# Three waits of GpSimd on VectorE in the state-space and sparse-MLP stage of a two-layer kernel

**Trace summary.** The page is one execution under the profiler, slowest core; times in us unless marked ns, Lnnn a source line. Parts: engine busy times, 40 slices in busy tenths (PEclk is TensorE's granted clock), DMA queues, the critical chain, the costliest instruction groups (busy, mean ns, idle before and its releaser), DMA issues. The chain is left out here.

```text
span 761.3 us, 13583 instructions
## 1 busy us (share of the span) xinstructions
PE 684.5 (90%) x3862; PEld 558.2 (73%) x3863; DVE 605.4 (80%) x1417; ACT 429.0 (56%) x963; POOL 332.5 (44%) x495
## 2 busy tenths in 40 slices
PE   3899999699999987999999989998997779888976
PEld 2788888466666655888888878887876568677865
DVE  7389898655555547888888989887869989999996
ACT  2276666422222215656566665667539668888762
POOL 6011165301001105666666644523207637777763
PEclk9999999899999999999999999999998988999989
DMA  7344354011111104222111211011000000000000
GB/s 250 104 139 153 114 223 167 15 35 56 42 42 47 43 28 113 59 88 77 41 42 55 56 42 43 29 31 40 16 1 0 1 1 1 1 2 28 2 1 28
DMA packets 34980, 42.93 MB, mean 56 GB/s; under 512 B 4720, under 2 KB 31152, under 8 KB 33904
## 3 DMA queue, kind: packets, MB, share of 16 engines
q1 hardware_dynamic: 32336, 35.21, 14.6%
q0 software_dynamic: 2592, 7.08, 2.8%
HBM read 33.10 MB, written 9.18 MB: 56 GB/s over the span
## 5 line engine op out<-in xcount | busy, mean ns | idle before, releaser
L1452 ACT ACTIVATE sc<-sc,nmax 128x128 f32<-128x128 f32 (+3 forms) x128 | 71.4, 559 | 57.6 <-DVE nmax L1519 57.5
L807 PE MATMUL ps<-ew,xT 128*128 x184 | 84.7, 604 | 0.7 <-ACT xT L840 0.4
L2009 DVE TENSOR_TENSOR_SCAN hs<-da,ps 128x512 f32<-128x512 f32 x64 | 74.2, 1198 | 0.4 <-PE ps L1798 0.4
L1528 DVE TENSOR_SCALAR sc<-sc,rrec 128x128 f32<-128x128 f32 (+3 forms) x128 | 64.7, 505 | 4.5
L1378 PE MATMUL ps<-ident,sc 128*128 128x128 f32 x320 | 58.1, 280 | 10.0 <-DVE sc L1528 9.6
L771 POOL DMA_DIRECT2D y_scratch<-e_y x22 | 12.1, 549 | 123.6 <-DVE e_y L870 123.6
L64 POOL TENSOR_SCALAR wq_h<-wq_raw 128x256 fp32r<-128x256 f32 x48 | 19.9, 415 | 103.9 <-PE ps L59 65.7
L1445 ACT ACTIVATE pT_h<-ps 128x128 fp32r<-128x128 f32 (+3 forms) x128 | 55.2, 431 | 16.9 <-PE ps L1378 14.2
L1533 DVE TENSOR_TENSOR pT_l<-ps,pT_h 128x128 fp32r<-128x128 f32 (+3 forms) x128 | 61.6, 484 | 3.1 <-ACT pT_h L1445 0.8
L589 DVE SCALAR_TENSOR_TENSOR index<-irelu,small,index 128x128 f32<-128x128 f32 (+3 forms) x128 | 63.4, 554 | 0.8 <-ACT irelu L565 0.2
L1519 DVE CUSTOM_DVE_ANT_0 sc<-ps,index 128x128 f32<-128x128 f32 (+3 forms) x128 | 60.7, 482 | 3.3 <-PE ps L59 1.1
(11 more groups left out here) (240 smaller groups left out, 2161.8 us busy)
## 6 DMA issues: line engine op xcount, KB each, us to landing
ew<-in_L_experts SPq DMA_DIRECT2D x8, 1536.0 KB
wq_raw<-in_L_attn_wq SPq DMA_DIRECT2D x32, 128.0 KB, 2.2
wo_raw<-in_L_attn_wo SPq DMA_DIRECT2D x32, 128.0 KB, 2.2
slots_scratch<-zero_row SPq DMA_DIRECT2D x1, 2944.0 KB, 10.9
xg<-slots_scratch SPq DMA_DIRECT2D x23, 128.0 KB, 2.0
y_scratch<-e_y POOLq DMA_DIRECT2D x22, 128.0 KB, 2.0
wq_raw<-in_L_attn_wq_idx SPq DMA_DIRECT2D x16, 128.0 KB, 2.3
xg<-in_L_mlp SPq DMA_DIRECT2D x8, 256.0 KB, 2.7
```

The lines of the kernel that those rows point to most:

```text
L807: last = pe.matmul(ps[:, bank, :], xT[:, u, k, :], ewf[:, bass.ds(e * WE + (at + k * HE), HE)], start=k == 0, stop=k == KD - 1)
L1452: act.activation(pr[:, u, j, 0:width(j)], sc[:, u, j, 0:width(j)], ACT.Exp, bias=nmax[:, u, j:j + 1], scale=-1.0, accum_out=rowsum[:, u, j ...
L1528: dve.tensor_scalar(pr[:, u, j, 0:width(j)], pr[:, u, j, 0:width(j)], rrec[:, u, j:j + 1], None, ALU.mult).then_inc(pr_ready, 1)
L2009: dve.tensor_tensor_scan(hs[:, p % RH, k, :], da[:, p % RD, k, :], ps[:, DB + k, :], 0.0, ALU.mult, ALU.add).then_inc(s_scan, 1)
```

**Timings so far.**

| what | value |
|---|---|
| median of three runs | 764.42 us (761.05 to 766.5) |
| profiled execution, its span | 762.93 us, 761.3 us |
| TensorE matmul busy | 684.5 us (90%) |
| VectorE busy | 605.4 us (80%) |
| ScalarE busy | 429.0 us (56%) |
| GpSimd busy | 332.5 us (44%) |
| scans L2009 | 64, 74.2 us, mean 1198 ns |
| input scaling on GpSimd L1727 | 96, 52.1 us, mean 561 ns |
| low halves L1743 | 8, 26.4 us, mean 3296 ns |
| sum pair L2062 and its like L2064 (both 128x512) | 8 each, means 870 and 552 ns |

**Computes.**

```python
def step(h, inp):                       # L1_attn: 16 states for each of 256 channels
    dt_t, Bp_t, C_t, x_t = inp
    dA = jnp.exp(dt_t[..., None] * A)
    h = dA * h + (dt_t * x_t)[..., None] * Bp_t[:, None, :]
    y = jnp.einsum('bdn,bn->bd', h, C_t)
    return (h, y)
...
def _sparsify_2to4(h):                  # L1_ffn: keep the two largest of each four
    g = h.reshape(B, S, I // 4, 4)
    a = jnp.abs(g)
    _, idx = jax.lax.top_k(a, 2)
    pos = jnp.arange(4)
    mask = (pos == idx[..., 0:1]) | (pos == idx[..., 1:2])
    return (g * mask.astype(g.dtype)).reshape(B, S, I)
h = silu(x @ w_gate) * (x @ w_up)       # 256 -> 1024
h_sparse = _sparsify_2to4(h)
return h_sparse @ w_down
```

**Modification.** GpSimd gets three more waits. Before the low-half subtraction of tile i it waits until VectorE has done the four comparison instructions of tile i+1. In phase 2 it waits, after its scaling of inputs and before its addition of states, until the three sum instructions of tile t+1 are done; in phase 3, at the same place, until its four bound instructions are. In a tile of three phases both waits stand in the last. Nothing else differs; the last tile has no such waits.

```diff
@@ lo_parts(i)
                         pool.wait_ge(ht_cp, 4 * i + 4)
                         if i > 0:
                             pool.wait_ge(dn_ps, i)
+                        if i + 1 < NT:
+
+                            pool.wait_ge(s_cmp, 7 * (i + 1) + 4)
                         pool.tensor_tensor(hT_l, hT, hT_h.bitcast(F32),
                                            ALU.subtract).then_inc(ht_lo, 1)
@@ for p in range(NU)
                         t, phases = place_of(p)
                         if p + 2 < NU:
                             scale_inputs(p + 2)
+
+                        if 2 in phases and t + 1 < NT:
+                            pool.wait_ge(s_cmp, 7 * (t + 1) + 7)
+                        if 3 in phases and t + 1 < NT:
+                            pool.wait_ge(s_sparse, 4 * (t + 1) + 4)
                         if p > 0:
                             add_state(p - 1)
```

**Outcome.** Faster: a run takes 1.4% less time than it did.

The changed kernel takes 752.84 us (median of four, 750.45 to 755.72) against 764.16 us for the kernel before, which then had four runs too. The ratio is 0.9856 with a 95% interval of 0.9806 to 0.9905, so 1.4% faster. Each ratio in this document comes from fast runs alone (two of the ten runs without the subtraction's wait count as slow) and is not the plain quotient of the medians. The profiled executions have spans of 751.0 and 761.3 us, a difference of 10.3 us.

What follows compares the result with a forecast made beforehand. VectorE was taken to set the pace from 640 to 740 us. Stalls removed over the covered tiles gave 9.9 us at best, less 2.5 us for remaining collisions and TensorE waits: 757.0 us predicted, range 753.0 to 761.5.

Steps and rivals of the forecast that it cites:

- VectorE bounds the stage, so a stall taken from it is span: From 640 to 740 us VectorE sets the pace; a microsecond taken there shortens the span equally, until TensorE's 90% limits.
- The stalls end with a GpSimd instruction: Some VectorE sparsifier instructions stall until a GpSimd instruction ends: a sum pair 1.41 against 0.42 us, a comparison 2.83 against 0.68.
- The gain by tiles: Covered tiles: first 1.5 us, the one at 640 us 1.1, four steady ones 1.0 each, last 3.3.
- the 9.9 us called the best case: Sum of the gains over the covered tiles, before remaining collisions and new waits are taken off: 9.9 us at best.
- The deduction of 2.5 us: Taken off for remaining collisions with unguarded scalings of inputs, and for TensorE waits when VectorE gets ahead: 2.5 us.
- GpSimd can afford to be late: GpSimd's additions start up to 3 us later, but their delayed scaled inputs have some 5 us; the subtraction starts 2 us later.
- Stalls priced one group at a time: Stalls of comparisons, sums and bounds were each priced by themselves, as in the last tile: 2.1, 0.4 and 0.8 us.

**Why the prediction was right in direction and too small in size.**

The forecast was 757.0 us, 7.4 us less than before, with 753.0 as its lower end; measured were 752.8 us, 11.3 us less. The forecast had put the chance of more than 1% faster at 0.45, just below that of no more than 1% either way (0.50).

The main cause of the outcome: in the last stage, where VectorE sets the pace, its instructions with two inputs in SBUF stood still while a GpSimd instruction ran, and the three waits together take these stalls away. With the same instructions VectorE was busy 162.91 us there instead of 175.38, 12.47 us less, and the span fell by 10.3 us (761.3 to 751.0); the time went from 764.2 to 752.8 us, 1.4%. TensorE's clock doesn't explain it: where the kernel before was granted 0.975 of full speed over a run it took 759.3 to 762.8 us, and the changed kernel at 0.974 took 750.5 to 753.0.

Below, the covered tiles are the seven of the eight MLP tiles whose comparisons, sums and bounds the waits guard: a first one, one around 640 us, four steady ones from about 651 us on, and the last.

**VectorE bounds the stage, so a stall taken from it is span.** Right for the full change, not one for one. In three of the steady tiles VectorE was busy 59.72 of 59.82 us before; after the change that stretch is 2.67 us shorter, with 3.45 us less VectorE busy time in it. With the wait on the bounds alone VectorE was busy 3.5 us less and waited 4.0 us more, and no time was gained.

**The stalls end with a GpSimd instruction.** Right, and shown by cutting the GpSimd instruction up. A comparison that took 2.83 us while GpSimd's 1024-column subtraction ran takes 0.68 us where GpSimd waits for it, and 1.21 us with no wait but the subtraction cut into four. In both cases in which they met it ended 0.54 us after the GpSimd instruction that it had met, the whole subtraction or its first quarter. If the two engines slowed each other in proportion to their overlap, cutting up the same work would not have shortened it. The page "SBUF — State Buffer" of the Trainium skill, section "Who interferes with whom", says that a VectorE instruction with two SBUF inputs contends with a GpSimd instruction that reads SBUF, for a shared pair of ports that is an exclusive lock, and that one with at most one SBUF input (outside the modes that use both pairs) does not. The trace agrees: 2.83 us against 0.68. It agrees too for VectorE's scans, which take one of their two inputs from PSUM: all 64 take 1.18 to 1.22 us each, before and after, also while GpSimd runs. In the other direction GpSimd's subtraction could stand back over three comparisons in a row, and then took 4.09 us instead of 2.35.

**The gain by tiles.** The first covered tile was put at 1.5 us, half of its stalls of 3 us as VectorE idles soon after; the next at 1.1, the four steady ones at 1.0 each, the last at 3.3. The traces show 1.69 us of span for the first (3.26 us of busy time), 0.92 for the next, 2.67 for the first three steady tiles, and 5.03 for the fourth steady and the last tile, where 4.3 was forecast. That is 10.3 us against the 9.9 us called the best case, so the terms were near.

**The deduction of 2.5 us is the step that was mis-sized.** It was taken off for collisions that remain and new waits, giving 7.4 us where the spans show 10.3. VectorE's idle time did grow by 2.15 us, but 1.57 us of that lay around the first covered tile, almost all of it waits for ScalarE, and was already counted by taking half there; elsewhere it was 0.6 us. And it was paid for by stalls that the forecast had left out. In the four steady tiles the bound instructions were taken as undisturbed at 1.7 us; they take 1.42 us when nothing meets them, so 1.69 to 1.89 us held 0.27 to 0.47 us of stall each, and the 1.81 us of the tile before them 0.39. These came from scalings of inputs, which the waits on the bounds push behind as well. VectorE's busy time fell by 12.47 us where the forecast had counted stalls of 11.4, before halving the first tile's.

**GpSimd can afford to be late.** Right. It waits 33.8 us in all for VectorE, and VectorE waits once more than before, for 0.24 us, for a transpose of scaled inputs. The subtraction takes 2.35 us behind the wait where it took up to 4.09 us beside the comparisons, so a later start cost little.

**Stalls priced one group at a time hold for the three waits together, not for one alone.** The prediction priced each group of stalls by itself and forecast only their sum. The subtraction's wait alone brought 0.5% (758.8 us), the sums' wait alone and the bounds' wait alone nothing (ratio 0.9995 each), and the sum of these is well short of 1.4%. With two of the three, the subtraction's and the sums', it was 0.8% (758.8 us), and the bounds rose to 1.93 to 2.81 us. Each wait alone did shorten the instructions that it covers, but other pairs met: with the subtraction guarded alone, five of the seven sum groups still held a stall of about 1.0 us; with the sums guarded alone, the bounds of six tiles took 2.51 to 2.73 us; with the bounds guarded alone, two comparisons of steady tiles rose from 0.68 to 2.87 us. Taking the subtraction's wait out of the full change lost nearly all of the gain (764.1 us, ratio 0.9965): in three steady tiles VectorE now began its comparisons 1.62 us before GpSimd's subtraction instead of 0.61 us, and with the first and the last covered tile five of them were caught. VectorE was busy 10.0 us longer than with all three waits, which is most of the 13.0 us by which the last stage grew; TensorE's lower granted clock in most of these runs (0.964 to 0.968 against 0.974) may have a part in the rest. The total came out near the forecast because all three waits were there.

**What to carry to other kernels.**

Where VectorE is the limit and GpSimd has slack, look in VectorE's timeline for equal instructions with unequal durations and put GpSimd's timeline beside it: here 0.42 and 1.41 us for the same sum was one sign of it, and all such stalls together were 12.5 us of VectorE's busy time and 10.3 us of span. Have GpSimd wait for VectorE's whole group, and guard every group that it can meet; in this kernel a wait for one group alone gave 0.5% or nothing, as other groups stayed or became exposed. Cutting the GpSimd instruction up shortened one stalled comparison (2.83 to 1.21 us) and gave no time, as other groups were met.

**What was unexpected of the hardware.**

Which engine stands back changes with small shifts of the start, and the engine that started first doesn't settle it alone. In the change without its subtraction's wait, a subtraction that starts 0.02 us after the start of a comparison stands back until VectorE's run of comparisons is over (4.08 us instead of 2.35), through two further comparisons. One that starts 0.11, 0.37, 0.41 or 0.42 us after a comparison's start lets that comparison finish and then holds the next (2.83 to 2.88 us). Three meetings that were harmless in the kernel before turned into stalls of 2.2 us in this way.

The distance between the starts doesn't order the cases either. With the wait on the bounds alone a subtraction that starts 0.15 us after a comparison's start, and with the wait on the sums alone one that starts 0.28 us after it, stood back to the end of the comparisons (3.35 and 3.21 us), and the comparison behind kept its 0.68 us. So between 0.11 and 0.42 us both outcomes occur. What grants the access at the border between two VectorE instructions these runs don't tell.

The time of the kernel without the subtraction's wait also spreads: its ten runs lie between 755.78 and 767.49 us. Those with one wait alone lie within 5.2 to 10.3 us of each other, and the four runs of the full change between 750.45 and 755.72. That the meetings make the spread is argued, not shown, since only one of the ten was profiled; the two shortest runs are also the two with the highest granted clock (0.975 and 0.977 against 0.964 to 0.968).
